# Scores in two halves around the turned second norm, and step 0 in another order

### What is the reference?

```python
mod = (silu(c) @ wmod).reshape(2, 6, 1, 128)
sa, ca, ga, sb, cb, gb = (mod[:, j] for j in range(6))
ga = (2 * (ga >= 0) - 1) * maximum(abs(ga), 0.25)
gb = (2 * (gb >= 0) - 1) * maximum(abs(gb), 0.25)
h = layernorm(x) * (1 + ca) + sa
x = x + ga * attention(h)                     # softmax(q k^T / sqrt(8)), keys row-31 .. row; @ o_w.T + o_b
h = layernorm(x) * (1 + cb) + sb
# experts on h: top 2 of h @ gate_w, softmax of the two
y[e] = layernorm(h + gelu(h @ w1[e] + b1[e]) @ w2[e] + b2[e]) * ln_g[e] + ln_b[e]
x = x + gb * sum_e weight[e] * y[e]
```

### What does the change do?

The scores are made in two parts, the masks and blocks 0 to 3, and blocks 4 to 7; in the bodies the first part stands ahead of the turn of `xn2`. b2 has a load and a semaphore of its own, earlier in the queue, and its setup on VectorE stands ahead of the first shift. In the front, `xn1` of step 1 stands behind all four shifts, and both sums with b_o stand on GpSimd ahead of w2's centring. In body 0 the masking of q stands behind `add_attn`, step 1's turn behind the turn of the fourth probability tile, and 13 zero matmuls stand where there were 8.

```diff
@@ -156,7 +156,7 @@
         loaded_x, loaded_mod, loaded_proj = sem("loaded_x"), sem("loaded_mod"), sem("loaded_proj")
         loaded_att, loaded_mask, loaded_bo = sem("loaded_att"), sem("loaded_mask"), sem("loaded_bo")
         loaded_ffn, loaded_f, loaded_rest = sem("loaded_ffn"), sem("loaded_f"), sem("loaded_rest")
-        loaded_w1, loaded_w2 = sem("loaded_w1"), sem("loaded_w2")
+        loaded_w1, loaded_w2, loaded_b2 = sem("loaded_w1"), sem("loaded_w2"), sem("loaded_b2")
         b2_moved = sem("b2_moved")
         ones_s, pad_s = sem("ones_s"), sem("pad_s")
         set_pool, set_act, set_pe = sem("set_pool"), sem("set_act"), sem("set_pe")
@@ -224,7 +224,7 @@
                 ins.then_inc(self.s, 1)
                 self.eng.wait_ge(self.s, self.n)
 
-        F_LOADS = [(b2, "b2"), (ln_b, "ln_b")]
+        F_LOADS = [(ln_b, "ln_b")]
         ALL_F = 16 * (len(F_LOADS) + 1)
         x_view = t["x"].rearrange("b (n p) d -> p (b n) d", p=P)
         out_view = out.rearrange("b (n p) d -> p (b n) d", p=P)
@@ -244,6 +244,7 @@
             load_pack("mask", loaded_mask)
             sp.dma_start(X[:, TILES:, :], x_view[:, TILES:, :]).then_inc(loaded_rest, 16)
             sp.dma_start(b_o[:, :], t["b_o"].partition_broadcast(P)).then_inc(loaded_bo, 16)
+            sp.dma_start(b2[:, :], t["b2"]).then_inc(loaded_b2, 16)
             load_pack("ffn", loaded_ffn)
             sp.dma_start(whole(w1), t["w1"]).then_inc(loaded_w1, 16)
             sp.dma_start(whole(w2), t["w2"]).then_inc(loaded_w2, 16)
@@ -371,6 +372,8 @@
                 rstd_front(n + 1)
                 for h in range(4):
                     low_w1(h)
+                add_b_o(0)
+                add_b_o(n + 1)
                 set_w2()
 
             def body(i, att, ffn, nxt):
@@ -381,9 +384,7 @@
                     coefficients(f, 0)
                 if ffn:
                     coefficients(f, 1)
-                if i == 0:
-                    add_b_o(0)
-                if nxt:
+                if nxt and i > 0:
                     add_b_o(n)
                 if ffn and att:
                     add_experts(f, 1)
@@ -782,7 +783,7 @@
                 v.tensor_tensor(b_o[:, :], b_o[:, :], zB[0][:, 0:D], ALU.add).then_inc(bias_o_s, 1)
 
             def set_ffn_bias():
-                dve.wait_ge(loaded_f, ALL_F)
+                dve.wait_ge(loaded_b2, 16)
 
                 pre.link(v.reduce_sum(b2_mean[:, :], b2[:, :], axis=AX))
                 pre.link(v.tensor_scalar(b2_mean[:, :], b2_mean[:, :], 1.0 / D, None, ALU.mult))
@@ -804,13 +805,13 @@
                 sum_b_o()
                 gated_b_o()
                 stats_front(n + 1)
+                set_ffn_bias()
                 shift(n, 0)
                 shift(n, 1)
-                normed_front(n + 1)
                 shift(n, 2)
                 shift(n, 3)
+                normed_front(n + 1)
                 set_w2_mean()
-                set_ffn_bias()
 
             def body(i, att, ffn, nxt):
                 n, f = i + 1, i - 1
@@ -824,14 +825,18 @@
                     add_ln_b(f)
                     scale(f, 0)
                     zsum(f, 1)
-                if nxt:
+                if nxt and i > 0:
                     mask_q(n)
                 if ffn and att:
                     scale(f, 1)
                 if att:
                     take_pv(i)
                     turn_attn(i)
+                if att:
                     add_attn(i)
+                if i == 0:
+                    mask_q(n)
+                if att:
                     normed_second(i)
                     take_h2T(i)
                 if ffn and att:
@@ -954,29 +959,31 @@
                                  h2_hi[:, i % 2, :], h2_lo[:, i % 2, :])
                 last.then_inc(up_done, 1)
 
-            def scores(i):
-
-                pe.wait_ge(k_ready, i + 1)
-                pe.wait_ge(q_ready, i + 1)
-                if i > 0:
-                    pe.wait_ge(x1_s, i)
-                    pe.wait_ge(p_out, 4 * i)
+            def scores(i, part):
+
                 b, at = here(i)
                 rows = [slice(g * GC, (g + 1) * GC) for g in range(GROUPS)]
                 lead = 1 if at == 0 else 0
-                for g in range(GROUPS):
-                    if lead:
-                        mm(S[g][:, 0:KEYS], rep16[rows[g], :], mask16[rows[g], 0, :], start=True, stop=False,
-                           skip_group_check=True)
-                    mm(by_key(S[g][:, lead * KEYS:]), rep16[rows[g], :],
-                       bc(mask16[rows[g], 1, :], 1, NBLK - lead), start=not lead, stop=False, skip_group_check=True)
-                for blk in range(NBLK):
+                if part == 0:
+                    pe.wait_ge(k_ready, i + 1)
+                    pe.wait_ge(q_ready, i + 1)
+                    if i > 0:
+                        pe.wait_ge(x1_s, i)
+                        pe.wait_ge(p_out, 4 * i)
+                    for g in range(GROUPS):
+                        if lead:
+                            mm(S[g][:, 0:KEYS], rep16[rows[g], :], mask16[rows[g], 0, :], start=True, stop=False,
+                               skip_group_check=True)
+                        mm(by_key(S[g][:, lead * KEYS:]), rep16[rows[g], :],
+                           bc(mask16[rows[g], 1, :], 1, NBLK - lead), start=not lead, stop=False, skip_group_check=True)
+                for blk in range(part * NBLK // 2, (part + 1) * NBLK // 2):
                     for g in range(GROUPS):
                         key = at + blk * BLK
                         last = mm(S[g][:, blk * KEYS:(blk + 1) * KEYS],
                                   q_st[rows[g], blk, :, :].rearrange("p h q -> p (h q)"), kT[rows[g], b, key:key + KEYS],
                                   start=False, stop=blk == NBLK - 1, skip_group_check=True)
-                last.then_inc(scored, 1)
+                if part == 1:
+                    last.then_inc(scored, 1)
 
             def turn(i, s):
                 pe.wait_ge(exped, 4 * i + s + 1)
@@ -1093,7 +1100,8 @@
                 bias_of_v()
                 keep_warm(2)
                 pe.wait_ge(mask_s, 1)
-                scores(n)
+                scores(n, 0)
+                scores(n, 1)
 
             def body(i, att, ffn, nxt):
                 n, f = i + 1, i - 1
@@ -1126,13 +1134,16 @@
                     turn(i, 2)
                 if ffn and att:
                     down(f, 1, 1)
-                if nxt:
+                if nxt and i > 0:
                     turn_x(n)
                 if ffn:
                     ln_b_sum(f)
                 if att:
                     values(i, 1)
                     turn(i, 3)
+                if i == 0:
+                    turn_x(n)
+                if att:
                     values(i, 2)
                 if nxt:
                     proj_k(n)
@@ -1152,14 +1163,16 @@
                 if att:
                     out_proj(i)
                 if i == 0:
-                    keep_warm(8)
+                    keep_warm(13)
                 if ffn and att:
                     down(f, 3, 0)
                     down(f, 3, 1)
+                if nxt:
+                    scores(n, 0)
                 if att:
                     turn_x2(i)
                 if nxt:
-                    scores(n)
+                    scores(n, 1)
                 if i == STEPS - 1:
                     keep_warm_last(4)
                 if att:
```

### Where does the old version spend its time?

One profiled execution on the slowest core, in us unless ns is written; L12 is line 12 of the kernel. 1 busy time (PEld: TensorE's weight loads), 2 busy tenths in 40 slices (PEclk: granted clock), 3 DMA queues, 4 the chain that ended last, 5 costly groups with the idle time before them and its releaser, 6 DMA issues.

```text
span 253.4 us, 7792 instructions
## 1 busy us (share of the span) xinstructions
PE 230.3 (91%) x3064; PEld 200.6 (79%) x3064; DVE 182.9 (72%) x570; ACT 155.5 (61%) x419; POOL 135.8 (54%) x254
## 2 busy tenths in 40 slices
PE   7976879999899989998999899998999899989960
PEld 3753539988898889887988799888988898869950
DVE  2689957767797859785887689686968596555275
ACT  2165515966498449846695749753984589257740
POOL 8044728246752668247715674366625760378075
PEclk9998879999999999999999999999999999999996
DMA  7940000000000000000000000000000000000000
GB/s 202 360 180 0 3 2 3 0 6 0 4 21 4 3 3 20 4 3 4 0 23 3 0 3 22 5 3 3 21 3 3 3 1 23 4 0 3 21 0 22
DMA packets 5652, 6.23 MB, mean 25 GB/s; under 512 B 336, under 2 KB 5104, under 8 KB 5360
## 3 DMA queue, kind: packets, MB, share of 16 engines
q1 hardware_dynamic: 5616, 5.74, 7.0%
HBM read 4.68 MB, written 1.05 MB: 23 GB/s over the span
## 4 chain that ended last, share of the span: by engine, by line
PE 64%; DVE 25%; POOL 5%; issue 3%; DMA 1%; ACT 1%; POOLq 0%; ACTq 0%; DVEq 0%
PE z L1013 11%; DVE q_st L594 6%; PE score L984 6%; PE score L976 5%; PE turns L871 5%; PE turns L872 4%; PE turns L873 4%; DVE ypart L664 3%; PE score L995 3%; DVE xn L574 3%; PE score L1060 2%; POOL rstd L344 2%; PE turns L1081 1%; PE turns L917 1%; PE turns L1071 1%
## 5 line engine op out<-in xcount | busy, mean ns | idle before, releaser
L1013 PE MATMUL z<-w,hid 128*128 128x128 f32 x480 | 61.6, 276 | 0.0
L1013 PEld LDWEIGHTS z<-w,hid 128*128 128x128 f32 x480 | 58.8, 191 | 3.1 <-issue 1.0
L488 ACT ACTIVATE hid<-turns,pack_ffn 128x256 f32<-128x256 f32 x96 | 38.6, 517 | 32.9 <-PE turns L873 32.9
L327 POOL TENSOR_TENSOR ypart<-ypart 128x256 f32<-128x256 f32 (+1 forms) x60 | 36.1, 601 | 18.4 <-DVE ypart L664 15.4
L313 POOL TENSOR_SCALAR zvar<-zss 128x4 f32<-128x4 f32 x32 | 8.0, 249 | 62.4 <-DVE zss L650 54.4
L664 DVE SCALAR_TENSOR_TENSOR ypart<-z,zcoef,ln_gG 128x128 f32<-128x128 f32 x120 | 34.1, 340 | 1.8 <-POOL zcoef L318 1.7
L314 POOL TENSOR_TENSOR zrstd<-zvar,mhalf 128x4 f32<-128x4 f32 x32 | 32.2, 1008 | 2.7
L871 PE MATMUL turns<-h_hi,w_hi 128*128 128x256 f32 x96 | 27.8, 290 | 0.2 <-DVE h_lo L732 0.2
L872 PE MATMUL turns<-h_lo,w_hi 128*128 128x256 f32 x96 | 27.0, 281 | 0.0
L873 PE MATMUL turns<-h_hi,w_lo 128*128 128x256 f32 x96 | 27.0, 281 | 0.0
L984 PE MATMUL score<-pack_proj,prob 128*128 128x128 f32 x128 | 21.5, 292 | 2.8 <-ACT prob L449 2.8
(11 more groups left out here) (157 smaller groups left out, 517.9 us busy)
## 6 DMA issues: line engine op xcount, KB each, us to landing
w<-in_w SPq DMA_DIRECT2D x2, 1024.0 KB, 8.3
out_x<-yout SPq DMA_DIRECT2D x8, 128.0 KB, 1.8
x_tokens<-in_x SPq DMA_DIRECT2D x1, 896.0 KB, 6.9
ln_g<-in_ln_g SPq DMA_DIRECT2D x1, 512.0 KB
pack_mod<-in_pack_mod SPq DMA_DIRECT2D x1, 385.0 KB, 3.1
pack_proj<-in_pack_proj SPq DMA_DIRECT2D x1, 193.0 KB, 4.2
pack_att<-in_pack_att SPq DMA_DIRECT2D x1, 130.5 KB, 4.1
x_tokens<-in_x SPq DMA_DIRECT2D x1, 128.0 KB, 3.0
```

Source lines behind the costliest of these rows:

```text
L327: cf.link(g.tensor_tensor(ypart[:, tt, at:at + n, :], ypart[:, tt, at:at + n, :], ypart[:, tt, at + n:at + 2 * n, :], ALU.add))
L488: last = a.activation(hid[:, e, c, :], up_bank(i, e)[:, c * STEP:(c + 1) * STEP], ACT.Gelu, bias=b1[:, e, c:c + 1])
L1013: last = mm(z_bank(f, q)[:, e * D:(e + 1) * D], hid[:, ee, c, tt * P:(tt + 1) * P], w2[:, ee * CH + c, :], start=False, stop=e == HALF - 1 ...
```

### How fast was the old version?

| | |
|---|---|
| time, median of 3 (lowest to highest) | 253.94 us (253.59 to 254.95) |
| the profiled execution: its own time, its span | 255.15 us, 253.4 us |
| granted TensorE clock, mean | 0.978 |
| TensorE matmul busy (PE) | 230.3 us, 91% |
| VectorE busy (DVE) | 182.9 us, 72% |
| ScalarE busy (ACT) | 155.5 us, 61% |
| GpSimd busy (POOL) | 135.8 us, 54% |
| chain that ended last, by engine | PE 64%, DVE 25%, POOL 5%, issue 3% |

### Did it help?

The kernel now needs 3.4% less time.

The changed kernel takes 246.05 us (median of 4, 245.09 to 246.59) where the kernel before took 253.90 (253.59 to 254.95): ratio 0.9662, 95% interval 0.9626 to 0.9698. The profiled execution took 245.09 us. From the page of the changed kernel: its span, TensorE's busy time, the granted clock in 40 slices, and the chain that ended last by engine.

What follows compares the result with a forecast made beforehand. The prediction took a latency chain, not one engine, to bound the kernel where the change acts. Its terms summed as 253.9 - 3.0 (six steps) - 4.0 (step 0) = 246.9 us, range 244.6 to 249.8.

Steps and rivals of the forecast that it cites:

- What bounds: Where the change acts: a latency chain bounds the kernel, not one engine; TensorE waits 0.64 us for xn2 each repeated step.
- The split of the scores: End of steps 1 to 6: masks and half the blocks fill the wait for xn2; 0.5 us each, 3.0 us.
- the last wait h2_lo: End of a repeated step: h2_lo comes at about 93.7 us, becoming the last wait; up matmuls at 93.75 instead of 94.25.
- Step 0, 4.0 us: Step 0: earlier division and turn, with shorter scores, start the up matmuls about 4.0 us sooner.
- the division of the attention by its sums: Step 0, VectorE: the division starts near 26.7 us instead of 31.84, as soon as pv is done.
- b2's setup at 0.7 us of later shifts: Front, VectorE: placing b2's setup ahead of the shifts makes them about 0.7 us later.
- the stretch from turn to gate: Step 0, behind the turn: shorter scores add to the turn's gain, giving about 4.0 us in all.
- From the division to the turn: Step 0: division near 26.7 us, turn at about 33.5 instead of 36.94; rstd, q_st and zero matmuls give part back.
- rstd, the second norm's scale, wait for GpSimd's set_w2: Step 0: rstd waits until about 30.3 us for set_w2, now behind both add_b_o.
- a lesser part: Step 0, VectorE: q_st, moved behind add_attn, delays xn2 to about 33 us.
- full clock for the thirteen zero matmuls: Step 0, TensorE: thirteen zero matmuls cost 2.8 us at full clock, twice that at the lower level; mostly full clock assumed.
- The other side: Front: b2's late load holds VectorE 5 us while half scores only delay the turn; about 256 us; slower 0.03.

### Why was the prediction right, and where a term was mis-sized?

The main cause of the measured 0.9662 is that two chains of waits were shortened by reordering alone: step 0's by 5.4 us and the end of each of six steps by 0.55 us, 3.3 us together. In step 0, 4.1 us were gained ahead of the turn (transpose) of the second norm xn2, where the chain ran through VectorE, and 1.3 us between the turn and the gate.

- **What bounds.** The prediction said that a chain of waits bounds the kernel where the change acts, not one engine. This held. Nearly the same work in another order of issue gives 8.7 us in the traces, while TensorE's total busy time changed by only 3.5 us, and 1.7 us of that are the modulation's matmuls, which ran at another speed in that execution.
- **The split of the scores, 0.5 us a step, 3.0 in all.** Measured: the period, gate to gate, went from 27.09 to 26.53 us, 3.31 in all. With the scores whole again in the changed kernel the six periods took 162.53 us, as before (162.52); with the split alone in the kernel before they took 159.20 (159.21 in the changed kernel). Why half is right: with all scores ahead of the turn, TensorE stood idle for 0.64 us between turn and gate, the turn came 0.9 us later and the period was 27.4 us, longer than with all behind. The prediction named as the last wait h2_lo, the low half of the second norm, which the up projections read. In the changed kernel h2_lo is done (86.35 us) just before the gate's matmuls let the first up matmul start (86.42): it is level with the gate and no longer a wait.
- **Step 0, 4.0 us.** This is the step of the prediction that failed in size: 5.36 us measured. Two terms were too small, by about 0.7 us each. The first is the division of the attention by its sums, forecast for 26.7 us: it started at 26.0 on the clock of the kernel before (24.61 and the 1.40 us by which this trace begins earlier). The prediction had put b2's setup at 0.7 us of later shifts (the subtractions ahead of the softmax). In fact its 1.3 us lay for the most part in the 1.0 us in which VectorE waited for the scores, and the first subtraction came only 0.1 us later. The second is the stretch from turn to gate, 2.68 us before and 1.42 now. Of these 1.26 us the forecast had booked 0.56; 1.01 are the shorter scores (with the scores whole in the changed kernel the stretch was 2.43), and 0.25 the clock's (below).
- **From the division to the turn, forecast 6.8 us and measured 6.8, by another wait.** The prediction let rstd, the second norm's scale, wait for GpSimd's set_w2 until 30.3 us. On the same clock set_w2 ended at 29.3, ahead of the statistics, so there was no such wait. What held the turn was q_st, which the prediction had named as a lesser part: VectorE worked on it until 31.6, the first half of the scores started behind it, after 0.71 us of an idle TensorE, and the turn stands behind that half. xn2 was done at 32.1 (forecast 33), the turn came at 32.8 (forecast 33.5, before 36.94). That the sum of this part came out so well is in part luck.
- **What step 0 is made of.** Putting one move back at a time made the gate of step 0 later by 2.21 us (b2's setup last), 2.26 us (xn1 between the shifts), 0.74 us (q_st ahead of the division) and 0.55 us (scores whole): 5.8 us where all together make 5.4, so they nearly add up. Each figure is of one traced execution and depends a little on how that one ran: with the split alone xn1 took 1.91 us and not 2.45, and the division came 0.52 us earlier than in the kernel before. The places of the b_o sums, of step 1's turn and the number of zero matmuls were not tried alone.
- **VectorE beside GpSimd.** What made b2's setup and xn1 so dear was GpSimd: xn1's two instructions took 2.45 us beside low_w1 (GpSimd makes the low half of w1) and 0.65 us behind it, b2's three wide ones 2.8 us beside set_w2 (GpSimd centres w2) and 0.77 us ahead of it. The Trainium skill, "SBUF — State Buffer", § SBUF: two separate sides, says that GpSimd and a VectorE instruction in a two-port mode or with two inputs in SBUF take a shared pair of ports as an exclusive lock, which an instruction keeps for its whole length. The measured lengths of these instructions agree; in which mode they ran no trace shows. The shifts, which read PSUM, took 0.69 us beside low_w1 too. Not every overlap costs: b2's cast took 0.21 us although a small GpSimd instruction (rstd, 128x2) is shown as running beside it.
- **The clock.** The prediction took full clock for the thirteen zero matmuls that fill TensorE's wait in step 0. It was 1.00, and they took 2.97 us (forecast 2.8). The drops of the clock in the kernel before are not a main cause. It was 0.57 over its eight zero matmuls, which took 3.24 us where eight took 1.90 at full clock. But they ended at 36.96 us and xn2 at 36.89, so the turn would have come hardly sooner; only the turn's own matmuls took 0.25 us more (0.69 and 0.44). And with b2's setup last TensorE's clock stayed at 1.00 from 20 to 35 us, just ahead of the gate, and 2.21 us were lost all the same.
- **The other side.** The way to a slower kernel that the prediction named, a late load of b2, did not come about: VectorE took b2 at 14.19 us, behind the statistics without a wait.
- **The total.** Forecast 246.9 us, measured 246.05. The two terms were too small by 0.3 and 1.4 us, 1.7 together, of which the medians show 0.85. They differ by only 7.85 us because each kernel's times lie in two groups, 1.1 to 1.3 us apart: three of the kernel before's four in its lower one, two of the changed kernel's four. Lower against lower (253.9 and 245.3) and upper against upper (254.95 and 246.6) it is 8.4 to 8.6 us, near the 8.67 of the traces.

### What carries over to other kernels?

Read the wait ahead of an instruction and the time that its result needs behind it as two budgets, and divide independent work between them: here half the scores on either side gained 0.55 us a step, all of them on the first side lost 0.35. Move short VectorE instructions that read and write SBUF away from long GpSimd ones before trying to make them shorter; the time of an instruction beside another engine is no measure of what it costs elsewhere. Where a kernel begins in one of two ways, cut the traces at a mark behind the beginning, or 1.4 us of chance are taken for the change.

### What did the runs show of the hardware?

**The modulation's matmuls run at one of two speeds, and the granted clock does not tell.** The modulation's sixteen matmuls in the changed kernel's trace, and in that of the kernel before:

```profile
4.94 1.02 PE L897 MATMUL score<-silu,pack_mod 128*128 128x2 f32 x8 [0.60 <-DVE silu L742]
5.83 1.14 PE L902 MATMUL z<-pack_mod,silu 128*128 128x128 f32 x8
```

```profile
4.94 1.84 PE L892 MATMUL score<-silu,pack_mod 128*128 128x2 f32 x8 [0.60 <-DVE silu L741]
6.64 2.05 PE L897 MATMUL z<-pack_mod,silu 128*128 128x128 f32 x8
```

They start at the same 4.94 us, and take 2.0 us in one and 3.75 in the other, while both stretches show a granted clock of 1.00. The faster beginning was seen in the changed kernel and with the scores whole behind the turn and with the split alone (b_oG at 13.17, 13.17 and 13.30), the slower in the other traces (14.57 to 14.72), so it goes with the execution. The changed kernel's four times lie in two groups nearly that far apart (245.1 and 245.5, and twice 246.6 us). The Trainium skill, "TensorE: Matmul & The Clock Gate", § 🔬 Part 1: The HAM clock gate (the "warmup" mystery), says that the number of slow matmuls at the start varies from run to run. These traces agree: sixteen ran slowly in one and none of them in the other.

**The clock fell after some TensorE waits and not after others.** In the kernel before it was 0.57, a mean of its levels of 1.2 GHz (0.50) and 2.4 GHz (1.00), behind a wait of 2.5 us, and 0.64 behind one of 2.2 us; with the split alone it was 0.59 behind one of 3.8 us. From 16 to 20 us it was 0.57 in the three traces in which TensorE had waited 1.20 or 1.22 us ahead of step 0's scores (b2's setup last, xn1 between the shifts, q_st ahead of the division), and 1.00 in the three in which it had waited 0.95 or 0.96 us there (the kernel before, the changed kernel, the scores whole behind the turn). But with b2's setup last it stayed at 1.00 behind 1.7 us later on, and with all scores ahead of the turn it was 0.53 behind waits of only 0.71, 0.64 and 0.27 us. What tells these cases apart stays open. With all scores ahead of the turn the lower level cost 1.5 us of a period, as TensorE's up matmuls are the chain there and stood 0.21 us apart in place of 0.12.
